# The last batch of a fused attention and MLP block: its products ahead of the sums of the batch before, and its last four units ranked one by one

### What is the reference?

```python
def _sparsify_2to4(h):
    B, S, I = h.shape
    g = h.reshape(B, S, I // 4, 4)
    a = jnp.abs(g)
    _, idx = jax.lax.top_k(a, 2)
    pos = jnp.arange(4)
    mask = (pos == idx[..., 0:1]) | (pos == idx[..., 1:2])
    return (g * mask.astype(g.dtype)).reshape(B, S, I)
h = jax.nn.silu(jnp.einsum('bsh,hi->bsi', x, w_gate)) * jnp.einsum('bsh,hi->bsi', x, w_up)
h_sparse = _sparsify_2to4(h)
return jnp.einsum('bsi,ih->bsh', h_sparse, w_down)
...
x = x + gb * _L0_ffn_ref(h, L0_ffn_w_gate, L0_ffn_w_up, L0_ffn_w_down)
```

### What does the change do?

In the last batch TensorE used to run eight down units of batch 6 between and behind the products of batch 7, each behind the product after which its input was there. Now only three of them stand between the products (behind units (0,1), (0,3) and (1,1)), and the other five follow the last product. ScalarE's high parts of the last batch's first half, which overwrite what the down units (0, j) of batch 6 read, get a wait for the fourth of these. For the last half, VectorE no longer adds up all ranks and then masks all four units, but takes the smallest sums that one unit's rank needs, masks this unit and goes on to the next. Two of its four adds stay at two units a piece, and two become four of one unit each. The comparisons, the four masks and all TensorE work keep their number and sizes.

```diff
             unit(b, 1, 3)
             if last:
+
+                act.wait_ge(last_but_one_half_summed, 1)
                 kept_his(b, 0)
             scale_y(b - 1, y_after)
...
+        def rank_last():
+
+            for i in range(3):
+                compare(LAST, 1, i)
+            counted = 7 * (LAST * CT + 1) + 3
+
+            def add(step, u, first, second, op):
+
+                dve.wait_ge(rank_steps, counted + step)
+                dve.tensor_tensor(wins[:, u, :], first, second, op).then_inc(rank_steps, 1)
+
+            def keep_unit(step, j, op, at):
+                dve.wait_ge(rank_steps, counted + step)
+                dve.scalar_tensor_tensor(out=hid[1][:, j, :], in0=wins[:, j, :], scalar=at, in1=hid[1][:, j, :],
+                                         op0=op, op1=ALU.mult).then_inc(kept_full, 1)
+
+            add(0, slice(0, 2), beats[:, 0:4:3, :], beats[:, 1:5:3, :], ALU.add)
+            add(1, slice(0, 1), wins[:, 0:1, :], beats[:, 2:3, :], ALU.add)
+            keep_unit(2, 0, ALU.is_ge, 2.0)
+            add(2, slice(1, 2), wins[:, 1:2, :], beats[:, 0:1, :], ALU.subtract)
+            keep_unit(3, 1, ALU.is_ge, 1.0)
+            add(3, slice(2, 4), beats[:, 1:3, :], beats[:, 3:5, :], ALU.add)
+            add(4, slice(2, 3), wins[:, 2:3, :], beats[:, 5:6, :], ALU.subtract)
+            keep_unit(5, 2, ALU.is_le, 0.0)
+            add(5, slice(3, 4), wins[:, 3:4, :], beats[:, 5:6, :], ALU.add)
+            keep_unit(6, 3, ALU.is_le, 1.0)
...
         batch(B - 1, last=True)
-        for j in range(GROUP):
-            rank_part(B - 1, 1, j)
+        rank_last()
...
+        def last_products():
+
+            ahead = {(0, 1): 0, (0, 3): 1, (1, 1): 2}
+            for c in range(CT):
+                for j in range(GROUP):
+                    gate_up(LAST, c, j)
+                    if (c, j) == (0, 0):
+                        pe.wait_ge(h2_full_ready, KT * LAST)
+                        turn_y(LAST - 2)
+                    if (c, j) in ahead:
+                        down(LAST - 1, 0, ahead[c, j])
+            down(LAST - 1, 0, 3).then_inc(last_but_one_half_summed, 1)
+            for j in range(GROUP):
+                down(LAST - 1, 1, j)
...
-        batch(B - 1, last=True)
+        last_products()
         for c in range(CT):
             for j in range(GROUP):
                 down(B - 1, c, j, free=False)
```

More of the change, by code:

```diff
@@ L1001, in mlp_phase @@
     y_last_scaled = sem("mlp_y_last_scaled")
+    last_but_one_half_summed = sem("mlp_last_but_one_half_summed")
     down_summed = sem("mlp_down_summed")
@@ L1440, in down @@
                 mm.then_inc(down_summed, 1)
+            return mm
         def first_batch():
@@ L1462, in first_batch, with batch @@
             tail.project_out(HEADS - 1)
-        def batch(b, last=False, y=True, down_free=True):
+        def last_products():
[11 more added lines that the diff above has]
+                down(LAST - 1, 1, j)
+        def batch(b, y=True, down_free=True):
             for j in range(GROUP):
@@ L1471, in batch @@
                     turn_y(b - 2)
-                if j == 2 and not last:
+                if j == 2:
                     if y:
@@ L1483, in batch @@
             down(b - 1, 1, 1)
-            if not last:
-                turn_h(b + 1)
+            turn_h(b + 1)
             gate_up(b, 1, 3)
```

### Where does the old version spend its time?

One profiled execution on the slowest core, in us unless ns is written; L12 is line 12 of the kernel. 1 busy time (PEld: TensorE's weight loads), 2 busy tenths in 40 slices (PEclk: granted clock), 3 DMA queues, 4 the chain that ended last, 5 costly groups with the idle time before them and its releaser, 6 DMA issues.

```text
span 1561.9 us, 25669 instructions
## 1 busy us (share of the span) xinstructions
PE 1525.5 (98%) x8368; PEld 1327.2 (85%) x8368; DVE 1316.7 (84%) x2818; ACT 1130.4 (72%) x2516; POOL 962.7 (62%) x1208
## 2 busy tenths in 40 slices
PE   7999999999999999999999999999999999999996
PEld 6878888888888888888888888888888877888885
DVE  6888888888888888888888888888888877888877
ACT  5777777778777877777777777777777865555552
POOL 2767666766676667666766676667666744544453
PEclk9999999999999999999999999999999999999999
DMA  9445555556454545465546545554657541111100
GB/s 291 85 84 88 89 115 89 99 87 120 95 89 89 115 88 92 85 118 89 100 83 124 91 88 103 100 89 89 127 90 135 99 122 41 42 54 41 41 15 27
DMA packets 458629, 144.81 MB, mean 93 GB/s; under 512 B 435456, under 2 KB 449792, under 8 KB 458496
## 3 DMA queue, kind: packets, MB, share of 16 engines
q1 hardware_dynamic: 458496, 143.18, 47.1%
HBM read 25.70 MB, written 8.39 MB: 22 GB/s over the span
## 4 chain that ended last, share of the span: by engine, by line
PE 54%; DVE 20%; ACT 15%; issue 6%; DMA 3%; POOL 1%; SPq 0%; DVEq 0%; ACTq 0%
PE ring L791 25%; PE ring L865 8%; PE ring L1413 8%; PE out_ps L879 6%; ACT probs L512 5%; DVE probs L700 4%; PE out_ps L1437 4%; DVE pT_lo L687 4%; ACT half_hi L476 3%; DVE kT_lo L673 2%; ACT kT_hi L458 2%; DMA turned_hi<-half_hi 2%; ACT zT_hi L458 2%; DVE probs L706 1%; DVE v_lo L673 1%
## 5 line engine op out<-in xcount | busy, mean ns | idle before, releaser
L421 POOL TENSOR_TENSOR half_lo<-probs,half_hi 128x512 f16<-128x512 f32 (+3 forms) x512 | 508.0, 1022 | 18.3 <-DMA turned_lo<-half_lo 15.6
L415 POOL TENSOR_SCALAR probs<-probs,row_inv 128x512 f32<-128x512 f32 (+3 forms) x512 | 265.0, 537 | 404.8 <-DVE row_inv L709 404.8
L512 ACT ACTIVATE probs<-probs,neg_max 128x512 f32<-128x512 f32 (+3 forms) x512 | 284.7, 556 | 270.6 <-DVE neg_max L706 270.0
L706 DVE CUSTOM_DVE_ANT_0 probs<-probs,key_rel 128x512 f32<-128x512 f32 (+3 forms) x512 | 263.5, 533 | 56.6 <-DVE probs L700 2.0
L700 DVE TENSOR_SCALAR probs<-ring 128x512 f32<-128x512 f32 (+1 forms) x384 | 227.3, 592 | 2.9 <-POOL half_lo L421 2.2
L476 ACT CAST half_hi<-probs 128x512 f16<-128x512 f32 (+3 forms) x512 | 207.8, 458 | 3.5 <-DMA turned_hi<-half_hi 2.9
L482 ACT ACTIVATE pT_hi<-turned_hi 128x1664 fp32r<-128x1664 f16 x128 | 204.4, 1597 | 0.0
L1069 POOL TENSOR_TENSOR kept_lo<-hid,kept_hi 128x512 fp32r<-128x512 f32 x62 | 103.4, 1694 | 146.2 <-ACT kept_hi L1133 146.2
L687 DVE TENSOR_SCALAR pT_lo<-turned_lo 128x1664 fp32r<-128x1664 f16 x128 | 177.9, 1390 | 1.6 <-DMA turned_lo<-half_lo 1.4
L791 PE MATMUL ring<-kT_hi,qT_hi 128*128 128x512 f32 (+3 forms) x512 | 167.7, 328 | 7.0 <-DVE kT_lo L673 6.9
L865 PE MATMUL ring<-pT_lo,v_hi 128*128 128x512 f32 (+3 forms) x512 | 165.5, 323 | 0.0
(11 more groups left out here) (164 smaller groups left out, 4055.0 us busy)
## 6 DMA issues: line engine op xcount, KB each, us to landing
xin<-x SPq DMA_DIRECT2D x8, 512.0 KB, 4.7
attn_T<-out_T SPq DMA_DIRECT2D x7, 512.0 KB, 3.9
x<-x SPq DMA_DIRECT2D x7, 512.0 KB, 4.0
attn_in<-attn_T SPq DMA_DIRECT2D x7, 512.0 KB, 4.9
out<-y_out SPq DMA_DIRECT2D x7, 512.0 KB, 3.0
wq_raw<-wqT SPq DMA_DIRECT2D x4, 512.0 KB, 10.1
wk_raw<-wkT SPq DMA_DIRECT2D x4, 512.0 KB, 10.5
wv_raw<-wvT SPq DMA_DIRECT2D x4, 512.0 KB, 10.7
```

The lines of the kernel that those rows point to most:

```text
L415: pool.tensor_scalar(blk, blk, row_inv[:, n:n + 1], PROB_SCALE, ALU.mult, ALU.mult).then_inc(probs_ready, 1)
L421: pool.tensor_tensor(half[1][:, cols], probs[:, AREA[i]:AREA[i] + WIDTH[i]], half[0][:, cols], ALU.subtract).then_inc(half_lo_ready, 1)
L512: act.activation(blk, blk, ACT.Exp, bias=neg_max[:, i:i + 1], scale=-1.0, accum_out=row_sum[:, n:n + 1]).then_inc(exp_done, 1)
L706: dve.tensor_tensor_reduce(blk, blk, key_rel[:, S - WIDTH[i]:S], -SLOPE[h], 3e38, ALU.add, ALU.min, neg_max[:, i:i + 1]).then_inc(max_read ...
```

### What were the times without the change?

| what | value |
|---|---|
| time, median of 3 runs | 1565.69 us (1564.74 to 1567.13) |
| the profiled execution: its own time, its span | 1563.69 us, 1561.9 us |
| TensorE matmul, VectorE, ScalarE, GpSimd busy in the span | 98%, 84%, 72%, 62% |
| last unit's gate and up products end | 1531.51 us into the span |
| comparisons of the last half end | 1543.02 us |
| TensorE's idle time before the last four down units | 4.59 us |
| granted TensorE clock at 1549 to 1552, and at 1553 to 1558 | 0.50, and 1.00 |

### What was expected?

The prediction took the last 60 us as bound by a chain, not one engine. TensorE ending 4.1 us earlier, capped at 3.9 us by batch 6's store, was summed to 3.8 us off: 1561.9 us, range 1560.2 to 1563.9.

### Did it help?

New time over old: 0.9966, so close to no change.

The changed kernel took 1560.9 us (median of 7 runs, 1557.63 to 1563.74), the kernel before in the same 7 rounds 1567.12 us. The ratio is 0.9966, with a 95% interval of 0.9956 to 0.9977, so the change takes off 3.6 to 6.9 us. The profiled execution took 1560.33 us, its span was 1558.4 us, 3.5 us shorter than the span before.

A forecast was written before the change was run, and what follows sets the result against it.

The forecast's parts named there:

- VectorE's three waits for silu: Behind the products of units (0,3), (1,2) and (1,3): all vanish, 2.64 us, so the last half's comparisons end 2.6 us earlier.
- The first mask after two adds in place of four: In the last half's ranking: one add of two units and one of one unit before the mask, about 1.5 us sooner.
- the last four down units 4.1 us sooner: On TensorE at the kernel's end: these units can start 4.1 us earlier, near 1544.6 us.
- The last four down units again take 7.33 us: On TensorE at the end: if their duration stays 7.33 us, TensorE ends 4.1 us earlier.
- VectorE's last mask and its two low parts 0.7 us later: In the last half: some 0.7 us later than the 2.6 us alone would give, off TensorE's path while it is slow.
- the way to a slower kernel: GpSimd's low parts block VectorE, TensorE's clock stays low: 3 to 5 us more, about 1566.5 us; slower given 0.03.
- The store of batch 6: At the end: takes 3.0 us to land before the last add overwrites its buffer, capping the gain at 3.9 us.
- The sum: Whole kernel: 3.8 us off, 1561.9 us; faster by over 0.2% was given 0.66.

### Why was the prediction right?

Below, "the stretch" is the last part of the kernel, from the start of VectorE's first `hid` product of the last batch to the start of its last pair of residual adds. It is measured in one trace of each kernel: 52.64 us before, 48.40 us after. "The ranking" is VectorE's adds over the comparisons of the last half.

**What the time is made of.** The main cause of the measured gain of 3.6 to 6.9 us is that VectorE, which sets the pace of the last batch, no longer waits for silu behind three late products. With the new order of TensorE's work alone, the ranking began 2.86 us sooner (34.98 us into the stretch, in place of 37.84), and the kernel took 0.9977 of the time before (95% interval 0.9967 to 0.9987). The rest comes from the ranking unit by unit: alone it shortened the stretch by 1.38 us and gave a ratio of 0.9984 (0.9975 to 0.9993). 2.86 and 1.38 are the 4.24 us by which the stretch of the whole change is shorter.

**VectorE's three waits for silu, forecast to give 2.64 us.** Right, and 0.2 us too small. All three (0.59, 1.19 and 0.86 us) are gone. The rest is that VectorE's records overlap by some 0.08 us when it doesn't stand still: instructions of 0.68 us follow each other by 0.60. Each wait removed gives that back too. A fourth wait, of 1.19 us before the product of unit (1,0), was not in the forecast and is in both kernels. The profile of the changed kernel names GpSimd, but the product starts as its silu ends (1520.67 to 1521.26 us), and this silu stands on ScalarE behind the high part of VectorE's own last mask of batch 6 (from 1520.14 us). So TensorE's order can't remove it; no run moved that silu.

**The first mask after two adds in place of four, forecast as 1.5 us, and with it the last four down units 4.1 us sooner.** Right: the down units started 5.73 us behind the first add of the ranking before and 4.12 us after, and 4.46 us sooner by the whole stretch.

**The last four down units again take 7.33 us, so TensorE ends 4.1 us earlier.** The number came out by luck (7.39 us, 4.4 us earlier), as two things that the forecast left out of its sum cancelled. Before, these units ran at half clock for 3.4 us, after TensorE had stood still for 4.59 us. After, the granted clock was 1.00, yet the units waited another 1.00 us for VectorE's low parts. In the execution with a buffer of its own for the last result the clock did fall, and the units took 7.39 us as well. With the new order, the ranking of before and 12 matmuls that nobody reads in the gap, the clock stayed up, the down units took 6.10 us in place of 8.54, and the stretch was 48.56 us, against 48.40 with the whole change. In the kernel before, these 12 matmuls alone shortened the stretch by 1.23 us. So in the traces a kept clock brings nearly the 1.4 us that the ranking unit by unit brings; the forecast credited them to the earlier start alone. The runs are too coarse to show this: in the kernel before, the 12 matmuls gave a ratio of 0.9990 (0.9980 to 1.0000), and with the new order the medians are 1562.16 us with them and 1562.18 without.

The Trainium skill, on the page "TensorE: Matmul & The Clock Gate", in "What's actually happening", says that the clock is decided in a window that runs freely and doesn't start anew with the kernel. The traces agree with that: after the last matmul before the gap the clock fell 2.9 us later in one execution, 3.8 in another and 4.6 in the kernel before, and held through a gap of 2.99 us in the changed kernel.

In the trace with the new order alone the clock was at half for 6.8 us in place of 3.4, and the same 24 matmuls took 8.54 us in place of 7.33. So its stretch was 50.97 us, only 1.67 us shorter than before, though the ranking began 2.86 us sooner. Why the clock stayed down longer there is open.

**VectorE's last mask and its two low parts 0.7 us later than the earlier ranking alone would give.** Right: the residual adds of batch 6, VectorE's work right behind them, came 2.16 us sooner, 0.7 us less than the 2.86 us that the ranking came sooner. That is the price of two more adds and of more steps that wait for the one before. The forecast named as the way to a slower kernel that GpSimd holds up VectorE's short instructions for about a microsecond each. That was true of two of them, and it was not new: in the kernel before one mask and one low part took 1.76 and 1.77 us in place of 0.69, in the changed kernel two adds took 1.76 and 1.40 in place of 0.69 and 0.43. With GpSimd's two low parts moved to VectorE they took 0.69 and 0.42 us, and the stretch fell by a further microsecond, to 47.40 us. The Trainium skill, on the page "SBUF — State Buffer", in "Who interferes with whom", has VectorE and GpSimd share one pair of ports under an exclusive lock; that run and these rows agree.

**The store of batch 6, forecast to cap the gain at 3.9 us, as the last adds overwrite its buffer.** Right as a mechanism: the last adds waited 1.04 us for this store, which took 2.94 us. It is hardly a cap, though. With a buffer of its own for the last result the stretch became only 0.26 us shorter, for TensorE's own chain was nearly as long.

**The sum.** 3.8 us were forecast, the stretch gave 4.24 us and the medians of the 7 rounds 6.2 us. No trace shows that the change gives more than 4.24 us: the interval of the measured gain reaches down to 3.6 us, the kernel before had medians of 1565.80 and 1565.78 us in two later series of 24 and 18 runs, against 1567.12 here, and the start of the compared stretch moved by up to 4.3 us between traces.

### What carries over to other kernels?

At the end of a kernel, look for the engine that sets the pace there and ask which product it waits for: work with slack (here five down units whose banks nobody needed soon) belongs behind that product, and an engine order written for the steady state is not the right one for the last turn. Give the first consumer its input before the whole group is ready, but count what the later members lose, and keep two engines that block each other out of a stretch of many short instructions. When small gains are to be attributed, compare a stretch with fixed ends in the traces, as the span of the rest can differ by more than the gain, and take more than one trace of a kernel where the clock may fall: two executions of the same 24 matmuls differed by 1.21 us.

### What did the hardware show beyond that?

- Behind a gap of TensorE of 2.98 us the granted clock was 0.52, behind one of 2.99 us it was 1.00, in kernels that don't differ up to there.
- Once down, the clock stayed at half for 3.4 us in two executions, and for 6.8 us in a third, in which it fell 0.85 us before the matmuls began. A matmul of 512 columns follows the one before it by 0.43 us then, and by 0.23 us at full clock.
- Twelve matmuls whose result nobody reads shortened the compared stretch of the kernel before by 1.23 us, in one trace.
